# Four-bit rounding of the feed-forward weights and the low-rank addition moved from VectorE to GpSimd

### Which function is being tuned?

```python
def simulate_quantize_int4(w):
    scale = jnp.max(jnp.abs(w)) / INT4_QMAX          # INT4_QMAX = 7
    q = jnp.clip(jnp.round(w / scale), -8.0, 7.0)
    return q * scale

def _L0_ffn_ref(x, kernel, bias, a, b):              # kernel 512 x 512, a 512 x 16, b 16 x 512
    w = simulate_quantize_int4(kernel)
    y = jnp.einsum('bsd,df->bsf', x, w) + bias
    lora = jnp.einsum('bsr,rf->bsf', jnp.einsum('bsd,dr->bsr', x, a), b)
    return y + lora
...
x = x + attention(layernorm(x))
x = x + _L0_ffn_ref(layernorm(x), ffn_kernel, ffn_bias, ffn_a, ffn_b)
```

### Which lines change?

The six operations on `w_ffn` that VectorE ran after steps (0, 5) and (0, 7) become eight on GpSimd, since the joint subtraction and addition is made of two there, spread over steps (0, 4) to (1, 1). GpSimd's subtraction of the low halves moves from (1, 0) and (1, 1) to (1, 4) and (1, 5), and ScalarE's high halves and scalings from (1, 0) to (1, 2) and (1, 3).

```diff
--- before.py
+++ after.py
@@ -262,6 +262,7 @@
                   "ffn": [(wffn[:, :, n * HALF:n * HALF + HALF], w_ffn[n], FFN) for n in range(2)]}
 
         CONSTS = 8
+        clipped, rounded, unbiased = map(sem, ("clipped", "rounded", "unbiased"))
 
 
         x_loaded, bn1, mv1, ve1, rstd1, xn1, xhi, xlo = map(sem, (
@@ -1027,7 +1028,7 @@
 
 
             prepared = {(0, 5): [lambda: out_high(0), lambda: out_high(1), scale_ab],
-                        (1, 0): [lambda: ffn_high(0), lambda: ffn_high(1)]}
+                        (1, 2): [lambda: ffn_high(0)], (1, 3): [lambda: ffn_high(1)]}
 
             def last(g):
 
@@ -1212,10 +1213,32 @@
                         weights()
 
 
-            prepared = {(0, 5): [lambda: low_half_on_pool(pool, "out", 0)],
-                        (0, 6): [lambda: low_half_on_pool(pool, "out", 1)],
-                        (1, 0): [lambda: low_half_on_pool(pool, "ffn", 0)],
-                        (1, 1): [lambda: low_half_on_pool(pool, "ffn", 1)]}
+            def quantise_clip(n):
+
+                pool.wait_ge(up_done, 3)
+                pool.tensor_scalar(w_ffn[n], w_ffn[n], int4_inv, INT4_MAX, ALU.mult, ALU.min).then_inc(clipped, 1)
+
+            def quantise_round(n):
+
+                pool.wait_ge(clipped, n + 1)
+                pool.tensor_scalar(w_ffn[n], w_ffn[n], -8.0, ROUND, ALU.max, ALU.add).then_inc(rounded, 1)
+
+            def quantise_add(n):
+
+                pool.wait_ge(rounded, n + 1)
+                pool.wait_ge(ab_scaled, n + 1)
+                pool.tensor_scalar(w_ffn[n], w_ffn[n], ROUND, None, ALU.subtract).then_inc(unbiased, 1)
+                pool.wait_ge(unbiased, n + 1)
+                pool.tensor_tensor(w_ffn[n], w_ffn[n], ab[n], ALU.add).then_inc(w_ffn_done, 1)
+
+            prepared = {(0, 4): [lambda: quantise_clip(0)],
+                        (0, 5): [lambda: low_half_on_pool(pool, "out", 0), lambda: quantise_clip(1)],
+                        (0, 6): [lambda: low_half_on_pool(pool, "out", 1), lambda: quantise_round(0)],
+                        (0, 7): [lambda: quantise_round(1)],
+                        (1, 0): [lambda: quantise_add(0)],
+                        (1, 1): [lambda: quantise_add(1)],
+                        (1, 4): [lambda: low_half_on_pool(pool, "ffn", 0)],
+                        (1, 5): [lambda: low_half_on_pool(pool, "ffn", 1)]}
 
             def last(g):
 
@@ -1350,22 +1373,6 @@
                 link(scaled_by(OUT, OUT + 1, SUMUP))
                 dve.tensor_scalar(s_ffn, col(down, FFN), int4_step, 1.0 / XUP, ALU.mult, ALU.mult)
                 dve.scalar_tensor_tensor(s_out, col(down, OUT), 0.5, col(down, M), ALU.mult, ALU.mult).then_inc(up_done, 1)
-
-            def quantise_clip():
-                for w in w_ffn:
-                    last = dve.tensor_scalar(w, w, int4_inv, INT4_MAX, ALU.mult, ALU.min)
-                link(last)
-
-            def quantise_round():
-
-                for w in w_ffn:
-                    last = dve.tensor_scalar(w, w, -8.0, ROUND, ALU.max, ALU.add)
-                link(last)
-
-            def quantise_add():
-                for n, w in enumerate(w_ffn):
-                    dve.wait_ge(ab_scaled, n + 1)
-                    dve.scalar_tensor_tensor(w, w, ROUND, ab[n], ALU.subtract, ALU.add).then_inc(w_ffn_done, 1)
 
             def gate_weights():
 
@@ -1639,8 +1646,7 @@
                         weights()
 
 
-            prepared = {(0, 0): [lambda: take_tops(2)], (0, 3): [third_scales], (0, 5): [quantise_clip],
-                        (0, 7): [gate_weights, quantise_round, quantise_add]}
+            prepared = {(0, 0): [lambda: take_tops(2)], (0, 3): [third_scales], (0, 7): [gate_weights]}
 
             def last(g):
```

### Where does the old version spend its time?

How to read it: one execution, slowest core, us unless ns; L and a number is a source line. 1 busy time by engine, 2 the same in 40 slices (tenths; PEclk the granted TensorE clock), 3 DMA queues, 4 the chain that set the end, 5 groups by cost and what they waited for, 6 DMA issues and landing times.

```text
span 473.7 us, 12042 instructions; the slowest of 8 cores (469.2 to 473.7 us)
## 1 busy us (share of the span) xinstructions
PE 412.8 (87%) x4410; PEld 286.0 (60%) x4410; DVE 415.6 (88%) x898; ACT 322.6 (68%) x950; POOL 312.3 (66%) x298
## 2 busy tenths in 40 slices
PE   0375989688979999999999999999999999789676
PEld 0263667357746885678657864786578655655332
DVE  4898869998999999999999999999999879989651
ACT  1454659978875698469847985689658964886311
POOL 3984014646885788567856795669656965865881
PEclk9996779879989999999999999999999999989998
DMA  6986302330115011501251024202320232000301
GB/s 182 269 159 187 84 2 52 77 94 4 41 46 139 3 41 46 151 35 25 50 140 59 14 56 114 89 2 68 91 68 2 68 78 80 1 3 1 91 22 66
DMA packets 22666, 33.20 MB, mean 70 GB/s; under 512 B 6656, under 2 KB 7680, under 8 KB 22608
## 3 DMA queue, kind: packets, MB, share of 16 engines
q1 hardware_dynamic: 20640, 32.26, 25.5%
q0 software_dynamic: 416, 0.17, 0.3%
q10 hardware_dynamic: 1552, 0.01, 0.2%
HBM read 15.64 MB, written 4.19 MB: 42 GB/s over the span
## 4 chain that ended last, share of the span: by engine, by line
PE 41%; DVE 23%; POOL 16%; issue 11%; ACT 6%; DMA 2%; SPq 1%; DVEq 0%; POOLq 0%; ACTq 0%
PE wide L507 26%; POOL msum L1115 3%; DVE prob L1413 3%; PE ps_loc L553 3%; POOL prob L1174 3%; DVE negm L1416 3%; PE ps_pt L538 3%; DVE prob_t L1431 2%; DMA stage<-L_attn_qkv_w 2%; POOL qk_s L1103 2%; POOL stage L1118 2%; DVE prob_t L1430 2%; PE ps_prev L521 2%; DVE xin L364 2%; PE wide L562 2%
## 5 line engine op out<-in xcount | busy, mean ns | idle before, releaser
L847 ACT ACTIVATE prob<-prob,ebias,scales 128x128 f32<-128x128 f32 x256 | 123.0, 490 | 10.7 <-DVE ebias L1418 10.6
L1174 POOL TENSOR_TENSOR prob<-prob,pinv 128x512 f32<-128x512 f32 x64 | 66.7, 1043 | 82.2 <-DVE pinv L1423 82.2
L507 PE MATMUL wide<-xT,wqk 128*128 128x256 f16 x768 | 94.6, 283 | 4.5 <-DVE wqk L384 4.1
L507 PEld LDWEIGHTS wide<-xT,wqk 128*128 128x128 f16 x768 | 77.2, 102 | 16.5 <-DVE wqk L384 4.1
L841 ACT ACTIVATE prob<-ps_prev 128x512 f32<-128x512 f32 x60 | 35.6, 593 | 52.1 <-PE ps_prev L524 51.8
L1103 POOL TENSOR_TENSOR qk_s<-qk_f,qk_s 128x512 f16<-128x512 f32 x32 | 38.4, 1201 | 29.9 <-DVE qk_s L1505 29.9
L847 ACT ACTIVATION_READ_ACCUMULATOR prob<-prob,ebias,scales 128x1 f32 x256 | 50.4, 197 | 0.0
L1413 DVE COPY_PREDICATED prob<-own_mask,ps_own 128x512 f32<-128x512 int32 x64 | 46.8, 730 | 3.3 <-ACT prob L839 1.6
L507 PE MATMUL wide<-wffn,yT 128*128 128x512 f16 x192 | 46.6, 395 | 0.3
L1430 DVE TENSOR_TENSOR prob_t<-ps_pt,prev_t 128x512 f32<-128x512 f32 x64 | 42.6, 666 | 4.3 <-PE ps_pt L538 4.0
L1416 DVE TENSOR_REDUCE negm<-prob 128x4 f32<-128x512 f32 x64 | 43.9, 686 | 2.2
(11 more groups left out here) (239 smaller groups left out, 928.7 us busy)
## 6 DMA issues: line engine op xcount, KB each, us to landing
q_st<-qk_s SPq DMA_DIRECT2D x96, 64.0 KB, 2.0
k_st<-qk_s SPq DMA_DIRECT2D x96, 64.0 KB, 2.0
xin<-L_attn_x SPq DMA_DIRECT2D x8, 512.0 KB, 4.6
stage<-L_attn_x SPq DMA_DIRECT2D x8, 512.0 KB, 4.3
y<-stage SPq DMA_DIRECT2D x16, 256.0 KB, 2.5
stage<-L_attn_qkv_w SPq DMA_DIRECT2D x4, 512.0 KB, 10.3
vals<-L_attn_qkv_w SPq DMA_DIRECT2D x1, 1024.0 KB, 17.3
prob_t<-L_attn_rkv_w SPq DMA_DIRECT2D x1, 512.0 KB, 12.6
```

What stands on the lines that cost most here:

```text
L507: mm = pe.matmul(outp, lhs(a, k), rhs(b, k), start=(t == 0), stop=(t == len(terms) - 1))
L847: ins = act.activation(prob[:, slot(g, s), h, :], prob[:, slot(g, s), h, :], ACT.Exp, scale=s_exp, bias=ebias[:, s % 2, h:h + 1], accum_ou ...
L1174: pool.tensor_tensor(prob[:, slot(g, s)], prob[:, slot(g, s)], pinv[:, s % 2].unsqueeze(2).to_broadcast([P, HQ, P]), ALU.mult).then_inc(no ...
```

### How fast was the old version?

| | |
|---|---|
| timed runs, us | 491.96 median of 3 (475.85 to 492.58) |
| profiled execution, us | 475.43 |
| its span on the slowest core, us | 473.7 (all cores 469.2 to 473.7) |
| busy: PE / PEld / DVE | 412.8 (87%) / 286.0 (60%) / 415.6 (88%) |
| busy: ACT / POOL | 322.6 (68%) / 312.3 (66%) |
| chain that ended last | PE 41%, DVE 23%, POOL 16%, issue 11%, ACT 6% |
| granted TensorE clock, mean of the slowest core | 0.956 |

### What did the forecast say?

VectorE was taken to bound the weight preparation (83 to 121 us), busy 36.40 of 38 us. At most 6.5 us gained less 4 given back made 2.5 us, from 475.43 to 473 us; range 467 to 491.

### What happened to the run time?

Change in run time: +2.1%.

The changed kernel is slower by about 2%: the ratio of its time to that of the kernel before is 1.0209 (95% interval 1.0165 to 1.0253). Its four timed runs took 485.49, 486.27, 504.64 and 510.81 us, 495.45 in the median; those of before, with one more, 483.99 us in the median (475.85 to 492.58).

The account below looks back on a forecast made before the run.

Parts of the forecast that it names:

- the price of a tensor_scalar on GpSimd: Feed-forward weight preparation: six tensor_scalars of 1,024 elements at 1.5 us each, 9 us, estimated from a 0.73 us one-input operation over 512.
- what this work costs the queue: GpSimd, 83 to 121 us: normalisations that release the transposes come behind 14.5 us of new work; 2 us given back.
- the additions: Two GpSimd additions of 1,024 elements in the weight preparation, forecast at 2.76 us, as two of 512 take.
- what VectorE gives back: Weight preparation: 8.1 us leave VectorE; at most 6.5 us become time, 2.7 from clips, 3.8 from roundings and additions.
- the low halves in the next group: GpSimd's 4.3 us of low halves move to the next group; 1 us given back for work behind them.
- the other side: If a GpSimd tensor_scalar costs 3 us or more, over 9 us added, normalisations delay TensorE and VectorE: about 482 us.
- VectorE beside GpSimd: VectorE's copies and tensor_scalars stretch beside GpSimd's work; 1 us of the gain given back.

### Why was the prediction wrong?

The forecast was 473 us, 2.5 us faster than the profiled execution of the kernel before (475.43 us), with a range of 467 to 491 us. Measured was a kernel 2.1% slower (1.65 to 2.53%). The median, 495.45 us, lies outside the range because two of the four executions took 504.64 and 510.81 us; the other two, 485.49 and 486.27 us, lie inside it, but 12 to 13 us above the forecast and on the other side of the kernel before.

**The main cause is the length of the eight operations in GpSimd's in-order queue.** They take 25.07 us in the changed kernel. With each of them cut to one column, and everything else in place, the median span of cores with a granted clock above 0.93 is 473.25 us; with them whole it is 482.1 us, 8.9 us more (8.85, of runs on two chips; such cores of the kernel before have 472.1 and 472.2 us on the two chips of the experiments). With six of the eight over half their columns it is 478.55 us. All spans below are medians of such cores. The length acts through what stands behind each operation: the normalisations and the low half of x, for which TensorE stood still for 3.50 and 3.08 us, where in the kernel before it had waited 1.96 us and not at all.

**The step that failed most: the price of a tensor_scalar on GpSimd.** The sum put it at 1.5 us for 1,024 elements, from a select over 512 elements with one input that took 0.73 us. The clips took 3.83 and 3.70 us, the roundings 3.64 and 3.63, the subtractions 2.78 and 2.77: 20.4 us where 9 were forecast. The three forms had been given one price, although they differ: two arithmetic operations in one instruction 3.6 to 3.8 us, one 2.8. The trace of the kernel before had no such row, and an operation of another kind was taken in its place. The Trainium skill's "GPSIMD Engine Reference", "Elementwise — side-by-side cycle accounting", gives 769 ns for 512 elements in the best case of a tight loop; this would be an estimate of 1.5 us for 1,024. The trace does not come near that best case: the measured ones are 1.8 to 2.5 times it.

**A second step: what this work costs the queue.** The sum gave back 2 us for 14.5 us of new work on GpSimd. With the six tensor_scalars over half their columns the eight operations take 15.9 us, near the forecast work, and this kernel is 5.3 us slower than the one with them on one column (2.3 us of work), and 6.45 us slower than the kernel before. From 15.9 to 25.07 us of work the span grows by 3.55 us more. Both steps give 0.39 us of span for each us of length; by this rate, an estimate, 14.5 us would have cost 4.8 us and the wrong price added 4.1. So a right price alone would not have saved the forecast.

**Right, and of the forecast size: the additions.** Forecast 2.76 us, measured 2.36 each.

**Half right: what VectorE gives back.** The bound was 6.5 us. With clip and rounding left out and the addition on one column, all else as before, spans were 4.0 us shorter. The 2.7 us of the clips came as forecast, because the next copy of the scores by ScalarE set them. What the roundings and additions gave, 2.2 to 3.0 us depending on the core where 3.8 were hoped for, shrank by 1.6 to 2.0 within the next two steps: ScalarE's four operations on the weights, 4.5 us in one step, then ended last, and VectorE waited 3.44 us for the copy behind them. The sum treated the second part as free of ScalarE, as it had not the first.

**Mis-sized: the low halves in the next group.** They were given 1 us. Moving only them and ScalarE's high halves to the changed kernel's places, with VectorE quantising as before, cost 3.9 us in the median span. The two low halves of 2.13 us alone put the steps (1, 4) and (1, 5) back by 4.0 us, their full 4.3 us nearly, and they stand ahead of additions for which ScalarE waits in its own order. In the changed kernel with the low halves on one column, these two steps lose 0.3 to 0.5 us instead of 4.0, though its median span is only 0.9 us shorter, as some cores lose part of it again one step later, at the lower clock. The prediction read no row of the place to which it moved them; the question would have been what stands behind them there.

**Named, and its condition came true: the other side.** The prediction gave about 482 us for tensor_scalars of 3 us or more, with normalisations that hold up TensorE. Both happened; the time was 485.49 and 486.27 us, 3.5 to 4.3 us more. It had no chance of its own: 482 us is 1.4% above the kernel before, inside "within 2%" with its 0.87, and "slower by over 2%" had 0.06. That it came this near was in part luck: it counts each of 9 us of added length as a us of time, where the runs show 0.39, and keeps the 1 us for the low halves and the 6.5 us from VectorE, which cost more and gave less.

The whole, in median spans: -4.0 (VectorE relieved) + 3.9 (halves late) + 8.9 (length of the eight operations) = +8.8 us; measured +10.0. The 1.2 us that are left are no separate finding: the kernel with the eight operations cut to one column, which should by the first two terms equal the kernel before, is already 1.1 us above it. Against the forecast of -2.5 us this is 12.5 us: 2.5 that VectorE didn't give back, 4.1 of the price and 1.8 of the queue (4.8 where the sum had 3, its 2 us and the 1 us beside VectorE; both by the estimate of 0.39), 2.9 of the low halves, and the 1.2 us that are left.

**TensorE's clock made part of it.** From 100 to 110 us it was granted 0.50 of full speed (the level of 1.2 GHz) where the kernel before had 0.93, after TensorE had stood still twice, and twelve products that take 2.75 us at full clock took 4.63 (3.61 to 4.63 on the eight cores). That is 0.9 to 1.9 us in this place. It goes with the waits: with the eight operations cut to one column the second wait shrinks from 3.08 to 0.53 us and the twelve products take 2.75 us on every core. How much of the 8.9 us the clock makes in all was not separated.

**VectorE beside GpSimd** was given 1 us. There are such rows. This one ended as a GpSimd addition of 2.36 us did, which had begun at 116.59 us:

```profile
117.35 1.64 DVE L1463 TENSOR_SCALAR lnegm<-lnegm 128x8 f32<-128x8 f32 x1
```

Seven other instructions of this line took 0.17 us in the median. In all, VectorE's busy time is 413.2 us in the changed kernel and 409.0 with the eight operations on one column (medians of eight cores), for the same 892 instructions: 4 us longer. VectorE had idle time in the stretch, and how much of it became time of the kernel was not measured. By the Trainium skill's "SBUF — State Buffer", "Who interferes with whom", a tensor_scalar of VectorE in a two-port mode and a GpSimd instruction shut each other out for a whole instruction; this row of the trace agrees.

### What carries over to other kernels?

An operation that moves to another engine needs a price from that engine, for that kind of operation and that number of operations in one: where the trace has no such row, the sum must be tried at two and a half times the nearest one too (here 1.5 us became 3.8), and the chances must follow. And it needs a price for what it delays: here each us in the queue cost 0.39 us of time, and the forecast length alone (4.8 us by this estimate) would have cost more than the 4.0 us that VectorE gave back. In an in-order queue, ask of each new operation what stands directly behind it and who waits for that, at the place where it is put; GpSimd's busy share of 61% ahead of the change (23.28 of 38 us) said nothing of it. And when a relieved engine was the last to end, look for who is second in every step, not in the first alone.

### What did the hardware show?

- A tensor_scalar of GpSimd on float32 took 0.23 us for one column, 1.95 for 512 elements and 3.64 for 1,024 with two operations: 3.3 ns for an element (3.64 less 1.95, over 512), and 0.2 to 0.3 us to begin with. The first one of each kernel took longer (0.74, 2.34 and 3.83 us). With one operation it was 1.50 and 2.78 us: 2.5 ns. An addition of two tensors of 1,024 took 2.36 us, so subtracting a constant cost more than adding a tensor.
- VectorE did the same two-operation rounding of 1,024 elements in 0.68 us with GpSimd idle, 5.4 times faster. In the kernel before, its clips, of the same size and also of two operations, took 2.65 and 1.64 us (from 89.69 and 92.27 us), and beside them ran two subtractions of GpSimd:

```profile
89.67 2.12 POOL L395 TENSOR_TENSOR wout<-msum,wout 128x1024 f16<-128x1024 f32 x1
91.76 1.60 POOL L374 TENSOR_TENSOR xs<-xin,xs 128x512 f16<-128x512 f32 x1
```

  Each clip ended 0.55 us after one of them. So about 2.9 us of the 4.3 that the change took from VectorE there (4.3 less twice 0.68) seem to be waits beside GpSimd and not work. It is not shown: one constant of the clips is read from a tile, which may cost time too, and no run has the clips where GpSimd is idle.
- Two cores of one execution of the changed kernel with tiny low halves, with the same program and the same idle time ahead of a transpose (1.97 and 1.98 us), went on at different clock levels (granted 0.50 and 1.00 in the next 3 and 1.7 us), and 24 products a little later took 6.99 us on the one and 5.34 on the other; they had been 0.7 us apart and were 3.1 us apart one step later.
